# Experts stage: weight halves and rectified rows split on other engines

## The edit

GpSimd now rounds the four high pieces of each tile's weights (`tensor_copy`) in place of ScalarE. VectorE makes all four low pieces. ScalarE rectifies each half of a pair twice from PSUM, once to `act_out` and once straight into the rounded `hid` high part; VectorE's cast of the rectified rows is gone. Two of GpSimd's waits ahead of its indirect DMAs are now for subtractions that are all on VectorE.

```diff
@@ gpsimd
-            def low(n, k):
+            def high(n, k):
                 at = w_slot[n % 2] + k * PIECE
-                pool.wait_ge(w_high.sem, w_high.at(n, k + 1))
-                pool.tensor_tensor(kit.w_lo[:, at:at + PIECE], w_part(n, k), kit.w_hi[:, at:at + PIECE].bitcast(F32),
-                                   ALU.subtract).then_inc(w_low_g.sem, 1)
+                if k % 2 == 0:
+                    w_landed(pool, n, k // 2)
+                if k < 2:
+                    pool.wait_ge(up.sem, up.at(n - 2, pairs))
+                else:
+                    pool.wait_ge(down.sem, down.at(n - 2, pairs))
+                pool.tensor_copy(kit.w_hi[:, at:at + PIECE], w_part(n, k)).then_inc(w_high.sem, 1)
...
+                if n and n + 1 < n_tiles:
+                    high(n + 1, 0)
+                    high(n + 1, 1)
                 m = n + 3
                 if E <= m < n_tiles:
...
                     ups_split(pool, m - 2)
                     ask(w_raw[m % 2][0], "w_up", w_at[:, m - E:m - E + 1], w_asked[m % 2][0])
-                if n + 1 < n_tiles:
-                    low(n + 1, 2)
-                    low(n + 1, 3)
+                if n and n + 1 < n_tiles:
+                    high(n + 1, 2)
+                    high(n + 1, 3)
                 if E <= m < n_tiles:
                     downs_split(pool, m - 2)
                     ask(w_raw[m % 2][1], "w_down", w_at[:, m - E:m - E + 1], w_asked[m % 2][1])
@@ scalar
                 act.wait_ge(up.sem, up.at(n, q + 1))
-                act.wait_ge(hid_cut.sem, hid_cut.at(n, 2 * (q - 1)))
+                act.wait_ge(hid_cut.sem, hid_cut.at(n, q - 1))
+                act.wait_ge(down.sem, down.at(n, q - 2))
...
-                    last = act.activation(act_out[u % 2][:, j * half:(j + 1) * half],
-                                          ps_h[u % 4][:, j * half:(j + 1) * half], ACT.Relu, bias=column)
+                    for to in (act_out[u % 2], hid[u % 3][0]):
+                        last = act.activation(to[:, j * half:(j + 1) * half],
+                                              ps_h[u % 4][:, j * half:(j + 1) * half], ACT.Relu, bias=column)
                 last.then_inc(bent.sem, 1)
...
-                if more and n:
-                    high(n + 1, 0)
...
-                if more:
-                    high(n + 1, 3)
@@ vector
             def split(n, q):
                 u = n * pairs + q
                 dve.wait_ge(bent.sem, bent.at(n, q + 1))
-                dve.wait_ge(down.sem, down.at(n, q - 2))
                 hi, lo = hid[u % 3]
-                dve.tensor_copy(hi[:, :], act_out[u % 2][:, :]).then_inc(hid_cut.sem, 1)
-                dve.wait_ge(hid_cut.sem, hid_cut.at(n, 2 * q + 1))
                 dve.tensor_tensor(lo[:, :], act_out[u % 2][:, :], hi[:, :].bitcast(F32), ALU.subtract
                                   ).then_inc(hid_cut.sem, 1)
...
                 split(n, 2)
                 if more:
                     flip_out(n + 1)
+                    low(n + 1, 2)
                 split(n, 3)
+                if more:
+                    low(n + 1, 3)
```

More of the change, by code:

```diff
@@ L190 @@
 SIGNALS = ("taken w_split set_up set_up_v varied rooted normed flipped shaped cut projected q_high qk_cut qk_made v_cast v_made scored "
-           "ranked put w_high w_low_v w_low_g "
+           "ranked put w_high w_low_u w_low_d "
            "maxed crowned lowered shifted exped masked_off0 masked_off1 weighed mended mended_part quot_high sent stored "
@@ L1783, in experts @@
         w_high = kit.counter("w_high")
-        w_low_v = kit.counter("w_low_v")
-        w_low_g = kit.counter("w_low_g")
+        w_low_u = kit.counter("w_low_u")
+        w_low_d = kit.counter("w_low_d")
         biased = kit.counter("varied")
@@ L1798, in experts @@
         w_high.begin(parts)
-        w_low_v.begin(2)
-        w_low_g.begin(2)
+        w_low_u.begin(2)
+        w_low_d.begin(2)
         up.begin(pairs)
         bent.begin(pairs)
-        hid_cut.begin(2 * pairs)
+        hid_cut.begin(pairs)
         down.begin(pairs)
@@ L1821, in ups_split @@
         def ups_split(engine, n):
-            engine.wait_ge(w_low_v.sem, w_low_v.at(n, 2))
+            engine.wait_ge(w_low_u.sem, w_low_u.at(n, 2))
             engine.wait_ge(biased.sem, biased.at(n, 1))
         def downs_split(engine, n):
-            engine.wait_ge(w_low_g.sem, w_low_g.at(n, 2))
+            engine.wait_ge(w_low_d.sem, w_low_d.at(n, 2))
         @block.sync
@@ L1866, in ask @@
                                         ).then_inc(signal.sem, 16)
-            pool.sem_inc(w_low_g.sem, 2)
+            pool.sem_inc(w_high.sem, parts)
+            for k in range(4):
+                high(1, k)
             for n in range(n_tiles):
@@ L1891, in _ @@
         def _(act):
[L1892 to L1901, removed]
             def flip_out(n):
@@ L1923, in rectify @@
                     column = kit.column("b1", n * FT + f) if n < E else bias[n % 2][:, f:f + 1]
-                    last = act.activation(act_out[u % 2][:, j * half:(j + 1) * half],
-                                          ps_h[u % 4][:, j * half:(j + 1) * half], ACT.Relu, bias=column)
+                    for to in (act_out[u % 2], hid[u % 3][0]):
+                        last = act.activation(to[:, j * half:(j + 1) * half],
+                                              ps_h[u % 4][:, j * half:(j + 1) * half], ACT.Relu, bias=column)
                 last.then_inc(bent.sem, 1)
-            act.sem_inc(w_high.sem, parts)
             flip_out(0)
-            for k in range(2):
-                high(1, k)
             for n in range(n_tiles):
@@ L1934, in _ @@
                 rectify(n, 0)
-                if more and n:
-                    high(n + 1, 0)
                 rectify(n, 1)
                 if more:
-                    if n:
-                        high(n + 1, 1)
                     flip_out(n + 1)
@@ L1944, in _ @@
                     send(n - 1)
-                if more:
-                    high(n + 1, 2)
                 rectify(n, 3)
-                if more:
-                    high(n + 1, 3)
             send(n_tiles - 1)
@@ L2030, in low @@
                 dve.tensor_tensor(kit.w_lo[:, at:at + PIECE], w_part(n, k),
-                                  kit.w_hi[:, at:at + PIECE].bitcast(F32), ALU.subtract).then_inc(w_low_v.sem, 1)
+                                  kit.w_hi[:, at:at + PIECE].bitcast(F32), ALU.subtract).then_inc((w_low_u if k < 2 else w_low_d).sem, 1)
                 if k == 1:
@@ L2046, in _ @@
             dve.sem_inc(biased.sem, 1)
-            dve.sem_inc(w_low_v.sem, 2)
+            dve.sem_inc(w_low_u.sem, 2)
+            dve.sem_inc(w_low_d.sem, 2)
             table()
@@ L2082, in rise @@
                     if n:
-                        pe.wait_ge(w_low_v.sem, w_low_v.at(n, 2))
+                        pe.wait_ge(w_low_u.sem, w_low_u.at(n, 2))
                 pe.wait_ge(bent.sem, bent.at(n, q - 3))
@@ L2094, in fall @@
                 u = n * pairs + q
-                pe.wait_ge(hid_cut.sem, hid_cut.at(n, 2 * q + 2))
+                pe.wait_ge(hid_cut.sem, hid_cut.at(n, q + 1))
                 if q == 0 and n >= 2:
@@ L2098, in fall @@
                 if n and q % 2 == 0:
-                    pe.wait_ge(w_low_g.sem, w_low_g.at(n, q // 2 + 1))
+                    pe.wait_ge(w_low_d.sem, w_low_d.at(n, q // 2 + 1))
                 for j in range(2):
@@ L2133, in experts @@
             w_asked[s][part].end((EXTRA + 1 - s) // 2)
-    for s_ in (flipped, shaped, cut, biased, w_high, w_low_v, w_low_g, up, bent, hid_cut, down, summed):
+    for s_ in (flipped, shaped, cut, biased, w_high, w_low_u, w_low_d, up, bent, hid_cut, down, summed):
         s_.end(n_tiles)
```

## The program it belongs to

```python
T = Bb * Ss
xf = inputs.reshape(T, D)                    # D = 256
score = relu(xf @ rw1 + rb1) @ rw2 + rb2
_, topi = top_k(score, 2)                    # 8 experts, the top two
mask = zeros(score.shape, bool).at[arange(T)[:, None], topi].set(True)
gate = softmax(where(mask, score, -inf), axis=-1)
out = zeros_like(xf)
for e in range(8):
    h = relu(xf @ W1[e] + b1[e])             # 256 to 1024
    y = h @ W2[e] + b2[e]                    # 1024 to 256
    out = out + gate[:, e:e + 1] * y
```

## The kernel as it stood

| what | value |
|---|---|
| median of 3 runs | 2984.8 us (2978.95 to 2987.09) |
| profiled execution, its own time | 2984.99 us |
| its span in the trace | 2983.0 us |
| experts stage in the trace | about 1146 to 1456 us |
| busy in the span: PE, DVE, ACT, POOL | 77%, 62%, 34%, 23% |
| granted TensorE clock from 1200 to 1450 us | 1.00 |
| busy in 1350 to 1400 us: PE, DVE, ACT, POOL | 45.88, 40.06, 29.30, 31.91 us |
| one rectification on ScalarE, 128x256, mean | 478 ns |
| cast of a rectified pair on VectorE, shortest seen | 0.41 us |
| GpSimd subtraction of a second-matrix piece, 128x1024, mean | 2485 ns |
| GpSimd issue of the indirect DMA of the first matrix, mean | 991 ns |

### Its profile

One profiled execution on the slowest core, in us unless ns is written; L12 is line 12 of the kernel. 1 busy time (PEld: TensorE's weight loads), 2 busy tenths in 40 slices (PEclk: granted clock), 3 DMA queues, 4 the chain that ended last, 5 costly groups with the idle time before them and its releaser, 6 DMA issues. The chain is left out here.

```text
span 2983.0 us, 53111 instructions
## 1 busy us (share of the span) xinstructions
PE 2289.5 (77%) x19688; PEld 1742.6 (58%) x19688; DVE 1847.8 (62%) x3222; ACT 1017.2 (34%) x1636; POOL 696.4 (23%) x751
## 2 busy tenths in 40 slices
PE   0788877599978778999688885888788887886454
PEld 0556556455547647888555554777655556775432
DVE  6465557556646567987555554666456656775575
ACT  0344422144432244656233332222133331213433
POOL 2233321112211145766322321001012220001100
PEclk9999989799989898999799997998799998998766
DMA  2101110000010124655100000000000000001000
GB/s 78 66 32 63 63 43 11 11 9 7 7 38 8 61 73 147 207 199 199 53 18 26 28 22 3 5 5 7 10 8 13 13 14 5 2 2 45 0 0 28
DMA packets 40438, 121.63 MB, mean 41 GB/s; under 512 B 5800, under 2 KB 20799, under 8 KB 31872
## 3 DMA queue, kind: packets, MB, share of 16 engines
q1 hardware_dynamic: 31728, 76.19, 7.4%
q0 software_dynamic: 8592, 43.85, 4.5%
HBM read 90.91 MB, written 29.10 MB: 40 GB/s over the span
## 5 line engine op out<-in xcount | busy, mean ns | idle before, releaser
L595 DVE TENSOR_REDUCE b_top<-b_ps_unit 128x4 f32<-128x1024 f32 x128 | 156.7, 1224 | 220.5 <-PE b_ps_unit L711 220.5
L595 DVE TENSOR_REDUCE a_top<-a_ps_unit 128x4 f32<-128x1024 f32 x128 | 156.8, 1225 | 197.7 <-PE a_ps_unit L711 197.7
L508 ACT ACTIVATE b_probs<-b_ps_unit 128x1024 f32<-128x1024 f32 x128 | 131.1, 1024 | 366.1 <-PE b_ps_unit L733 366.1
L508 ACT ACTIVATE a_probs<-a_ps_unit 128x1024 f32<-128x1024 f32 x128 | 131.4, 1026 | 309.5 <-PE a_ps_unit L733 309.5
L417 POOL TENSOR_TENSOR b_o_lo<-b_o_one,b_o_hi 128x256 fp32r<-128x256 f32 x64 | 46.6, 727 | 454.6 <-ACT b_o_hi L514 454.6
L729 PE MATMUL b_ps_unit<-b_qk 32*128 32x256 f32 x1024 | 94.4, 438 | 65.0 <-DVE b_top L595 46.7
L729 PE MATMUL a_ps_unit<-a_qk 32*128 32x256 f32 x1024 | 92.2, 428 | 50.3 <-DVE a_top L595 35.0
L417 POOL TENSOR_TENSOR a_o_lo<-a_o_one,a_o_hi 128x256 fp32r<-128x256 f32 x64 | 47.7, 745 | 338.6 <-ACT a_o_hi L514 338.6
L164 POOL TENSOR_TENSOR w_lo<-raw,w_hi 128x256 fp32r<-128x256 f32 (+11 forms) x128 | 121.6, 950 | 16.3 <-POOL w_hi L162 11.6
L1861 POOL TENSOR_TENSOR w_lo<-late_w_raw_down,w_hi 128x1024 fp32r<-128x1024 f32 x44 | 108.4, 2485 | 69.5 <-ACT w_hi L1900 69.5
L601 DVE RECIPROCAL b_o_one<-b_ps_out 128x256 f32<-128x256 f32 x64 | 111.8, 1748 | 14.5 <-PE b_ps_out L767 14.5
(11 more groups left out here) (520 smaller groups left out, 7633.3 us busy)
## 6 DMA issues: line engine op xcount, KB each, us to landing
regions<-a_zero SPq DMA_DIRECT2D x16, 1024.0 KB, 5.2
late_w_raw_up<-w_up SPq DMA_DIRECT2D x7, 1028.0 KB, 7.0
late_w_raw_down<-w_down SPq DMA_DIRECT2D x7, 1024.0 KB, 4.8
results<-experts_y_out SPq DMA_DIRECT2D x23, 256.0 KB, 5.0
x<-x SPq DMA_DIRECT2D x2, 2048.0 KB, 8.8
raw<-w_f SPq DMA_DIRECT2D x32, 128.0 KB, 2.2
raw<-w_tree SPq DMA_DIRECT2D x16, 256.0 KB, 2.8
raw<-w_swiglu SPq DMA_DIRECT2D x16, 240.5 KB, 2.7
```

Of the source, the lines that this page charges most:

```text
L508: act.activation(probs[t][:, :, :], ps_unit[:, :, S:2 * S], ACT.Exp, scale=scale).then_inc(exped.sem, 1)
L595: dve.tensor_reduce(top[:, i, :].rearrange("p (j r) -> p j r", r=32)[:, :, 0], ps_unit[:, :, 0:S], AX.X, ALU.max).then_inc(maxed.sem, 1)
```

## Expected

TensorE was taken to bound the experts stage, at full clock with small gaps. Terms of -13 + 9 + 10 = +6 us, and a little more for the next stage's weight cuts, gave 2992 us, 8 times in 10 between 2970 and 3010.

## On the chip

The kernel now needs 0.84% more time.

The changed kernel took 3007.4 us in the median of 4 runs (3006.4 to 3012.6), the kernel before 2983.6 us over 4 runs: a ratio of 1.0084, with a 95% interval of 1.0066 to 1.0103. The change costs 24 us. The profiled execution after the change took 3012.64 us, 5 us more than the median, and its span is 3010.8 us, 27.8 us more than the span before.

A forecast was written before the change was run, and what follows sets the result against it.

The forecast's parts named there:

- a little more: Experts stage, first eight tiles: a small unsized loss where the next stage's weight cuts meet GpSimd's casts.
- the ring: Fetched tiles: GpSimd and VectorE wait for each other, 15.0 or 14.5 us a tile against 13.4; 10 us lost.
- the wait for the rectified rows' low part: TensorE's wait in the experts stage, 15.7 us over 23 tiles; 13 us of it counted as won.
- a longer path through ScalarE: From transpose to next tile's first matmul: two activations more, a cast less; 0.4 us in 22 tiles, 9 us.
- The first gap: TensorE's 15.7 us wait for the rectified rows' low part, put down to GpSimd's 2.5 us subtractions; most goes with them.
- GpSimd's cast: High weight piece of 1024 columns on GpSimd: about 1.1 us, mostly shutting VectorE out.
- The strongest way to the other side: GpSimd's casts run beside VectorE's subtractions, the ring falls to 12.8 us and hides behind TensorE; at best 2972 us.

## Looking back

### Why the prediction was right in direction and short in size

**The main cause.** The kernel is slower because GpSimd's casts of the high weight pieces were put in its program behind indirect DMA issues that wait for VectorE's low pieces, while those low pieces wait for the casts. One turn of this ring takes 14.26 us (issues 3.1, before them 1.4, casts 4.1, VectorE 5.7), where a tile took 13.4 us before. With the same work and the order of GpSimd's issues and casts changed alone, the steady tiles fell to 12.75 us and the kernel from 3007.4 to 2979.9 us. With the casts back on ScalarE it took 2970.1 us. The new split of the weight halves alone took 3022.5 us, the double rectification alone 2978.4 us.

**The forecast and the outcome.** Forecast were 2992 us, between 2970 and 3010, from +6 us and a little more; measured were 3007 us, +24 us. The direction held, and so did the ring as the thing that costs time. The range held by 3 us, because it was 40 us wide and not because the sum was sound.

**The ring.** The prediction gave it 15.0 us a tile, or 14.5 us if the issue of the row fetch was no longer held up. The trace has 14.26 us. The issue of the rows fell from 1.8 to 0.97 us, while the issue of the first matrix came 0.78 us after VectorE's bias copy and not 0.3 us.

**The steps that failed.** The forecast added three terms: 13 us won from the wait for the rectified rows' low part, 9 us lost on a longer path through ScalarE, 10 us lost in the ring. While the ring is the longest thing in a tile, the other two are not added to it. The 13 us did not come: that wait grew from 15.7 to 24.1 us. What the longer path costs lies inside the ring's time. So the 4 us that these two terms take off together should not have been in the sum.

The 10 us were put down as half to two thirds of the ring's cost. In the trace the ring held in full, in every steady tile. The 10 us came near all the same, by luck: the ring's excess over a tile before was 0.84 us and not 1.1 us, and over the fetched tiles that is 12.6 us. The stage's 21.4 us, by the intervals between tiles, are these:

- The eleven steady intervals lost 8.4 us.
- Two intervals in which the next stage's weight cuts also lie in the ring took 16.5 us each, together 5.9 us more than before. The prediction had "a little more" for such cuts, and saw them as work that meets the casts, not as 2.2 us of a ring.
- At the end of the issues GpSimd made six casts in a row, and VectorE's low piece stood for 5.96 us. TensorE waited 5.12 us there, and its granted clock then fell from 1.00 to 0.50 for some 6 us. The last two intervals lost 5.3 us. Neither was foreseen; the prediction has the stage at full clock.
- At the stage's start GpSimd's casts slowed VectorE's small table operations, one from 0.23 to 1.11 us, and the way from the first of them to the low part of the first tile's transposed rows took 5.6 us in place of 3.2. Up to that point the stage lost 2.3 us, not foreseen either.
- The first seven intervals lost 0.4 us, and the part behind the last one was 1.0 us shorter.

**The first gap.** The prediction held that GpSimd's subtractions cause the wait for the rectified rows, and that most of its 15.7 us go with them. Most of it can be won: with the double rectification alone, and VectorE's cast gone, this wait fell to 2.3 us. But GpSimd's subtractions were still there, at 2.6 us each, so the cast's leaving was enough. Whether the subtractions' leaving would have done it without that was not tried.

**The longer path.** Rectifying twice was put at 9 us, from 0.4 us a tile. With the double rectification alone the wait for the transposed rows' low part grew by 6.6 us, 0.3 us a tile, and the stage was still 12.5 us shorter than before.

**GpSimd's cast.** The estimate of 1.1 us for 1024 columns, mostly exclusive, held: 1.0 us, and a low piece of VectorE's that meets one ends after it, in 2.03 us in place of 1.21. The Trainium skill, "SBUF — State Buffer", section "SBUF: two separate sides", has GpSimd and VectorE share a pair of ports by an exclusive lock that is held for a whole instruction, against VectorE operations with two SBUF inputs too. The trace agrees: 5.96 us for a low piece under six casts. It also agrees for operands from PSUM: in the kernel before, the low part of the transposed rows, which reads PSUM and SBUF, took 678 to 692 ns in all its 23 instances, though 21 of them lay partly beside a GpSimd subtraction.

This standing still is a part of the ring, and a part that decides. It adds 0.82 us to a low piece twice a tile; without it a turn would take about 12.6 us (an estimate: 14.26 less 1.64), less than the 13.4 us of a tile before. Alone it costs nothing: with the issues moved one low piece took 3.44 us, and the tile still 12.75 us. So, by this estimate, the loss needed both: the order of the waits, and the engines shutting each other out. Of these two only the order was tried alone.

**The strongest way to the other side.** It was that GpSimd's casts run beside VectorE's subtractions, so that the ring falls to 12.8 us and hides. They don't run beside each other (2.03 us for a low piece in place of 1.21). The 2972 us named for it were nearly reached all the same, at 2970 us, but by another way, with the casts off GpSimd.

### What to carry to other kernels

When work moves to an engine that also issues DMAs, draw the cycle of waits through both engines' program orders, and sum one turn. Compare the sum with the interval that the other limits allow, and take the larger; here that gave the interval to 0.03 us, while adding the terms and taking a fraction of the ring did not. Sum a turn anew where other work enters it and where the issues end. If the ring is the longer one, first move the issue that waits behind the work that others wait for: everything behind a wait in program order is held with it, and in this kernel the buffers were not needed so soon that one tile's delay mattered.

### What the runs showed of the hardware that was not expected

- The last 0.3 us of a DMA issue can count for GpSimd too. With the issues moved, low pieces that began 0.3 us before the end of the rows' issue, with two casts right behind it, ended 1.1 us after the casts, in 3.44 us. Those that began 0.7 us before its end took 1.22 us, and the two casts behind were held up (2.9 us in place of 2.03).
- An engine's waiting time says little by itself: GpSimd's issues of the second matrix waited 90 us for VectorE in a kernel of 2970.1 us and 47.6 us in the one of 3007.4 us that the ring slowed.
- The indirect issue of the rows took 1.89 us in the median before and 0.97 us in the mean after. In the kernel before a low piece of VectorE's had begun 0.15 us ahead of it; in the changed one VectorE stands idle then. With the casts on ScalarE its median was 1.72 us, again beside a low piece. With the issues moved it took 0.96 us where the low piece began 0.3 us after the issue, and 1.8 us the one time that it had begun before.
- Which of the two engines goes first isn't settled by who has waited longer. In the ring a low piece of VectorE's began 0.1 us after GpSimd's second cast and took 2.03 us. At the end of the issues four more casts followed, and all went ahead of the waiting low piece: 5.96 us. In the first tiles the engines took turns instead. A split that had waited since 1198.36 us ended at 1199.88, between two of GpSimd's casts, and the second cast was held up (1.50 us in place of 1.0). No run shows what decides between the two patterns.

```profile
1197.31 3.48 POOL L1866 CAST w_hi<-late_w_raw_up 128x1024 fp32r<-128x1024 f32 x2
1198.36 1.52 DVE L2029 TENSOR_TENSOR experts_hid_lo<-experts_act_out,experts_hid_hi 128x512 fp32r<-128x512 f32 x1
1199.28 1.50 POOL L1866 CAST w_hi<-late_w_raw_up 128x1024 fp32r<-128x1024 f32 x1
```
